# Cross attention: where the sums, the sums by head and the second value burst stand in the order of a unit

**Trace summary.** The page is one execution under the profiler, slowest core; times in us unless marked ns, Lnnn a source line. Parts: engine busy times, 40 slices in busy tenths (PEclk is TensorE's granted clock), DMA queues, the critical chain, the costliest instruction groups (busy, mean ns, idle before and its releaser), DMA issues. The chain is left out here.

```text
span 1287.3 us, 33014 instructions
## 1 busy us (share of the span) xinstructions
PE 1060.7 (82%) x12028; PEld 581.6 (45%) x12028; DVE 1000.2 (78%) x2503; ACT 873.7 (68%) x1778; POOL 405.2 (31%) x832
## 2 busy tenths in 40 slices
PE   5799995689999999999999999976678877178883
PEld 2344443234444444444444444434344446167772
DVE  7488866588888888888988888977799869745554
ACT  3488883178888988888888888963578833334442
POOL 3211113214151321515033150124425236545551
PEclk8699998689999999999999999998799989579997
DMA  6970004523233132311323122003720032111113
GB/s 165 219 148 34 3 2 121 141 72 76 64 76 85 50 93 70 93 59 43 97 81 85 50 60 67 12 3 102 148 51 2 2 102 71 58 28 41 41 40 113
DMA packets 76647, 92.31 MB, mean 72 GB/s; under 512 B 8463, under 2 KB 62711, under 8 KB 76488
## 3 DMA queue, kind: packets, MB, share of 16 engines
q1 hardware_dynamic: 72392, 83.90, 25.5%
q0 software_dynamic: 2496, 5.12, 1.4%
q10 hardware_dynamic: 1600, 1.18, 0.4%
HBM read 64.37 MB, written 27.02 MB: 71 GB/s over the span
## 5 line engine op out<-in xcount | busy, mean ns | idle before, releaser
L1483 DVE TENSOR_REDUCE MG<-bank 128x1 f32<-128x512 f32 x768 | 482.1, 682 | 71.9 <-PE bank L1244 69.7
L1392 ACT ACTIVATE PT<-bank 128x512 f32<-128x512 f32 (+1 forms) x624 | 335.6, 598 | 37.9 <-PE bank L1274 34.6
L1274 PE MATMUL bank<-QP,KP 54*128 54x256 bf16 (+1 forms) x1664 | 264.0, 274 | 25.9 <-ACT PT L1392 13.7
L1244 PE MATMUL bank<-KP,QP 54*128 54x512 bf16 (+1 forms) x1024 | 265.4, 342 | 13.9 <-DMA KP<-ctx_k_parts 13.3
L1294 PE MATMUL bank<-PT,VP 128*9 128x256 f32 (+1 forms) x2688 | 196.2, 365 | 0.8 <-ACT XT L1392 0.8
L1274 PEld LDWEIGHTS bank<-QP,KP 54*128 54x128 bf16 (+1 forms) x1664 | 94.3, 95 | 186.7 <-ACT PT L1392 89.9
L1572 POOL TENSOR_TENSOR MP<-MN,ZERO 128x4 bf16<-128x4 f32 x128 | 26.6, 208 | 407.2 <-DVE MN L1496 402.1
L896 PE MATMUL bank<-QP,KP 51*128 51x256 bf16 x512 | 95.8, 281 | 33.9 <-ACT QP L827 8.9
L1392 ACT ACTIVATE XT<-bank 128x512 f32<-128x512 f32 (+1 forms) x208 | 116.5, 600 | 8.9 <-PE bank L1274 7.2
L863 PE MATMUL bank<-KP,QP 51*128 51x256 bf16 x512 | 97.7, 287 | 4.5 <-DVE MG L988 1.5
L1294 PEld LDWEIGHTS bank<-PT,VP 128*9 128x9 f32 (+1 forms) x2688 | 75.9, 90 | 55.2 <-issue 20.4
(11 more groups left out here) (286 smaller groups left out, 2023.0 us busy)
## 6 DMA issues: line engine op xcount, KB each, us to landing
KP<-ctx_k_parts SPq DMA_DIRECT2D x128, 100.1 KB
ctx_k_parts<-KPARTS SPq DMA_DIRECT2D x16, 600.4 KB, 6.2
KP<-ctx_k_parts SPq DMA_DIRECT2D x128, 59.4 KB
CN<-in_ctx SPq DMA_DIRECT2D x8, 768.0 KB
RAW<-in_w_gate_up SPq DMA_DIRECT2D x8, 512.0 KB, 3.7
QP<-q_parts SPq DMA_DIRECT2D x20, 192.0 KB
ctx_k_parts<-KPARTS SPq DMA_DIRECT2D x16, 200.1 KB, 5.8
UQ<-bias_table SPq DMA_DIRECT2D x4, 768.0 KB, 8.1
```

The source lines that it names most:

```text
L1244: return nc.tensor.matmul(out, k.QP[half, p, b * S + 128 * qt:b * S + 128 * (qt + 1)], k.KP[half, p, a:a + w], start=True, stop=True)
L1274: return nc.tensor.matmul(bank[0:rows[t], S * at:S * (at + 1)], k.KP[half, p, 128 * t:128 * t + rows[t]], k.QP[half, p, b * S:(b + 1) * S] ...
L1392: nc.scalar.activation(PT[n % NP][0:rows[t], :], bank_of("s", g, t)[0:rows[t], :], ACT.Exp).then_inc(exp_done, 1)
L1483: nc.vector.tensor_reduce(MG[:, g % 4, 2 * s + qt, chunk:chunk + 1], bank[:, :], AX.X, ALU.max).then_inc(m_read, 1)
```

**Timings so far.**

- time, median of 3 runs: 1292.55 us (1283.06 to 1292.72)
- profiled execution, time: 1289.25 us
- its span: 1287.3 us
- PE busy, whole span: 1060.7 us (82%)
- DVE busy: 1000.2 us (78%)
- ACT busy: 873.7 us (68%)
- PE, DVE, ACT busy from 540 to 680 us (inside the cross attention): 130.59, 121.79, 121.56 of 140 us
- ACT idle ahead of the copy of the sums, 260 to 830 us: 19.5 us in 60 waits

**Task.**

```python
def _mha(x, ctx, mask, qw, qb, kw, kb, vw, vb):
    q = _split_heads(x @ qw + qb)
    k = _split_heads(ctx @ kw + kb)
    v = _split_heads(ctx @ vw + vb)
    scores = jnp.einsum('bqhd,bkhd->bhqk', q, k) / np.sqrt(D // H).astype(np.float32)
    if mask is not None:
        scores = scores + mask
    probs = jax.nn.softmax(scores, axis=-1)
    out = jnp.einsum('bhqk,bkhd->bqhd', probs, v)
    return out.reshape(x.shape[0], x.shape[1], D)
```

**Patch.** Three entries of the list move. The copy of the sums of a unit leaves the end of the unit's list and stands in the next unit's list behind the second tile (j = 1; the -1 names the unit before). The sums by head stand at j = 4 in place of j = 1. The second value burst stands ahead of the maxima rows in place of behind them, both at j = 7.

```diff
@@ -1083,13 +1083,15 @@
             plan.append(("h", T - 1, t // T))
         if j in (5, 10) and rounds:
             plan.append(rounds[j // 10])
-        if j == 1 and p == 0:
+        if j == 1:
+            plan.append(("o", 0, -1))
+        if j == 4 and p == 0:
             plan.append(("c", 0, 0))
         if j in bursts:
+            plan.append(("v", bursts[j], 0))
             if bursts[j] == 1:
                 plan.append(("m", 0, 1))
-            plan.append(("v", bursts[j], 0))
-    return plan + [("o", 0, 0), ("neg", 0, 2), ("split", 0, 2)]
+    return plan + [("neg", 0, 2), ("split", 0, 2)]
```

**Forecast.** The prediction took TensorE as the fuller engine in the cross attention, trading work with ScalarE through three score banks. 26 + 11 - 6 = about 31 us on 1292.55 gave 1324 us, range 1298 to 1344.

**Effect.** New time over old: 1.0297, so slower.

The changed kernel takes 1326.09 us (median of 10 runs, 1320.46 to 1332.95) against 1287.27 us for the kernel before, timed beside it (10 runs). The ratio is 1.0297, with a 95% interval of 1.0267 to 1.0327: 3.0% slower, about 38 us.

The account below looks back on a forecast made before the run.

Parts of the forecast that it names:

- the later maxima rows: Behind the second burst: their copy ends near 612.97, delaying the exponential about 0.35 us; half counted, 64 x 0.17 = 11 us.
- waits that go: Ahead of the transposes: a bank wait of about 0.1 us a unit disappears, a gain of 6 us.
- the sums by head: Their copy comes once in eight units, so its move was taken to cost nothing to speak of.
- The main cause is the first value burst's wait for the copy of the sums: Next unit's first value burst: TensorE waits about 0.4 us for the moved copy, 64 x 0.4 = 26 us.
- the copy was hidden where it stood: After the third burst: TensorE's refill almost wholly hides the 0.37 us copy; removing it gains some hundredths of a microsecond.
- The way to the other side: ScalarE paces the loop, its 0.21 us wait returns each unit: 13 us, 1279 us; chance 0.06 of over 1% faster.
- nothing hides the copy two exponentials later: After the next unit's second exponential: the 0.37 us copy ends near 607.97, with nothing to hide it.
- The prediction's first question: Cross attention: TensorE is fuller, so what counts is whether ScalarE's copies lie in time it would otherwise have idled.

**Why the prediction was right in direction and size, and where a step missed.**

What was forecast: 1324 us, 26 us for the sums, 11 us for the later maxima rows less 6 us of waits that go, and nothing for the sums by head. Measured: 1326.09 us, a ratio of 1.0297 (1.0267 to 1.0327), about 38 us and not 31. That the two times lie only 2 us apart is partly luck: the forecast started from 1292.55 us, and beside the changed kernel the kernel before took 1287.27.

**The main cause is the first value burst's wait for the copy of the sums, as forecast.** The products of a unit gather in one bank, and the next unit's first burst may not write it before ScalarE has copied the sums out. Moved two exponentials on, the copy ends after TensorE has reached that burst: 25.5 us of idle time of the matmuls in 56 units, and 2.8 us in seven more, where the trace names an exponential but the burst starts 0.10 us after the copy's end; the kernel before had none of it. The forecast was 64 x 0.4 = 26 us. With the copy one exponential earlier and all else as in the changed kernel, none of these waits is left, the ratio is 1.0049, and the stretch from the first to the last copy of the sums is 28.9 us shorter (596.4 us in place of 625.3). With only the copy of the sums and the sums by head moved, the ratio is 1.0226 and that stretch 35.0 us longer than before; so this half of the change cost some 29 to 35 us where 26 were forecast. The queue behind the burst is held up too: in the kernel after, the score product at 619.41 came behind the burst, though the exponential that frees its bank had ended at 618.01, and 1.71 us behind the last score product ahead of the burst, where the kernel before took 1.19. The Trainium skill, "PSUM — Partial Sum Buffer", section "Engine vs sequencer instructions", states that matmuls start and complete in program order; this trace agrees, as these 0.52 us more follow on the burst's wait of 0.45 us.

**That the copy was hidden where it stood was right.** In the kernel before, ScalarE idled 0.21 us and then copied, and the next exponential started 0.43 us after its score product began (606.16 to 606.59). With the copy gone from there it starts 0.42 us after it (616.51 to 616.93). The way to the other side, that ScalarE paces the loop and its wait would simply be returned, failed here. Two kernels show it that have the second burst and the maxima rows exchanged and no wait of the burst: with the copy at the end of the unit ScalarE idles 23.2 us ahead of the copy and 36.8 us for scores ahead of the exponentials; with the copy behind the next unit's first exponential it idles 1.4 and 57.8 us. The 21.8 us that went came back as 21.0 us of waits for scores. In the changed kernel these waits are 90.9 us, against 41.8 before, as the late scores come on top.

**That nothing hides the copy two exponentials later held for the burst alone.** A second ScalarE copy of the same shape there, of weights and with nobody waiting for it, cost nothing: ratio 1.000 (0.998 to 1.002). What costs is the burst's wait and not ScalarE's time, where the prediction had put first whether the copy lies in ScalarE's idle time.

**The maxima rows: the net was about right, one of its terms was too small, and the other cannot be read off.** The forecast was 11 - 6 = 5 us; with only the second burst and the maxima rows exchanged the ratio was 1.0029 (1.0008 to 1.0051), 3.8 us. But the waits ahead of the transposes that went were 14.2 us and not 6: one bank wait of 0.1 us a unit had been read where there were about 0.22. The later rows push the following exponential back by 0.45 us (0.87 us behind its score product in place of 0.42), where 0.35 was forecast. What that alone costs was not measured; if all of the 14.2 us had been gained, it would be 3.8 + 14.2 = 18 us by estimate, not 11. That the net came out nearly right was then luck.

**The sums by head: nothing was forecast, and by the trace they cost a little.** The time between two copies of the sums, averaged over the six middle batches, for the first four of the eight units of a batch (worked out from the starts of the copies in the timelines; unit 0 is the one with the sums by head; the second line has only the second burst and the maxima rows exchanged, the third is the changed kernel with the copy of the sums one exponential earlier):

| copy of the sums to the next, us | unit 0 | unit 1 | unit 2 | unit 3 |
|---|---|---|---|---|
| before | 10.83 | 9.16 | 9.68 | 9.67 |
| exchange alone | 10.94 | 9.37 | 9.56 | 9.56 |
| copy one exponential earlier | 11.34 | 9.41 | 9.60 | 9.59 |
| after | 11.81 | 9.89 | 10.08 | 10.08 |

Between the second and third line, which differ by the place of the sums and of the sums by head, only unit 0, of all eight, grows by more than 0.05 us: 0.40 us, and with one such place in each of seven batches that makes an estimate of 2.8 us. ScalarE's wait for the sums by head grew from 7.3 to 9.1 us. That it is their new place was not run by itself. The last line shows the main cause, 0.47 to 0.49 us on top of the third line in each of these units.

By the ratios the two halves, the sums with the sums by head and the exchange of burst and maxima rows, come to 2.26% + 0.29% = 2.55% of the 2.97%. The difference lies within the intervals, and the kernel before itself took 1287.27 us beside the changed kernel and 1294.85 us beside the halves, 0.6% apart. From the first to the last copy of the sums, one execution each, the halves cost 35.0 + 4.2 = 39.2 us and the whole change 37.5 us: that they cost more together than alone is not shown. A second bank for the sums, which would take the wait away and leave the copy at its place, was not tried.

**What to carry to other kernels.**

A copy that frees a buffer has two prices: the time of the engine that does it, and the moment by which the next writer needs the buffer. Look first for that writer: here moving the copy by one exponential, 0.5 us, made the difference between 0.5% and 3.0%. Idle time ahead of an instruction on an engine that does not set the pace is no gain to be had; compare the start of the next needed instruction with and without it, and if that start is bound by another engine, the idle time will merely stand elsewhere.

**What had not been expected.**

The prediction's first question was whether ScalarE's copies lie in its idle time. Yet an added 0.41 us of ScalarE work between two exponentials in each of 64 units, 26 us, in a loop in which ScalarE is busy 121.56 of 140 us, cost nothing (ratio 0.998 to 1.002). ScalarE was busy 125.40 of 140 us then, and its waits for scores had shrunk instead:

```profile
  PE bank L1277: 26.3, 52
```

In the kernel before, the same waits are 41.8 us; 15.5 us of the added 26 went into them. Where the other 10 us or so went was not followed up.
